# Two normalised inputs of an attention stage move from VectorE to ScalarE, with their shifts made by GpSimd

**Profile.** How to read it: one execution, slowest core, us unless ns; L and a number is a source line. 1 busy time by engine, 2 the same in 40 slices (tenths; PEclk the granted TensorE clock), 3 DMA queues, 4 the chain that set the end, 5 groups by cost and what they waited for, 6 DMA issues and landing times. The chain is left out here.

```text
span 2456.2 us, 35764 instructions
## 1 busy us (share of the span) xinstructions
PE 1920.1 (78%) x10252; PEld 1469.4 (60%) x10253; DVE 1676.1 (68%) x3193; ACT 1185.9 (48%) x2021; POOL 1483.1 (60%) x1118
## 2 busy tenths in 40 slices
PE   6787878796979787876599999907877784799970
PEld 2445454554555554644499999904655664699970
DVE  1789898989899898985644444436734897644438
ACT  2776767777777767773222222226632441111112
POOL 1799999898989898984133333335622420355532
PEclk9797979797989888887699999958987896799995
DMA  4111111111111010112411111142000014122226
GB/s 125 36 35 40 36 40 35 40 35 41 37 38 38 29 45 31 44 36 82 165 48 47 48 48 47 41 139 77 9 18 11 9 35 163 44 70 70 68 66 191
DMA packets 76781, 138.63 MB, mean 56 GB/s; under 512 B 10370, under 2 KB 47874, under 8 KB 75859
## 3 DMA queue, kind: packets, MB, share of 16 engines
q1 hardware_dynamic: 62994, 99.67, 12.3%
q0 software_dynamic: 13632, 37.24, 4.9%
HBM read 104.86 MB, written 32.01 MB: 56 GB/s over the span
## 5 line engine op out<-in xcount | busy, mean ns | idle before, releaser
L779 DVE TENSOR_TENSOR_SCAN a_hs<-a_dA,a_carry,a_hs 128x512 f32<-128x512 f32 x512 | 628.9, 1267 | 78.2 <-POOL a_hs L396 38.7
L396 POOL TENSOR_TENSOR a_hs<-a_u,a_b_bc 128x1024 f32<-128x1024 f32 x258 | 626.4, 2431 | 0.4
L921 PE MATMUL a_h_ps<-k_ident,a_hs 128*128 128x128 f32 x2064 | 326.6, 307 | 147.1 <-DVE a_acc L742 79.1
L921 PEld LDWEIGHTS a_h_ps<-k_ident,a_hs 128*128 128x128 f32 x2064 | 268.0, 158 | 270.8 <-DVE a_acc L742 75.5
L551 ACT ACTIVATE a_dA<-a_delta,a_a_neg 128x512 f32<-128x512 f32 x512 | 350.8, 688 | 31.2 <-DVE a_hs L779 29.3
L408 POOL TENSOR_TENSOR a_acc<-a_acc,a_part 128x512 f32<-128x512 f32 x242 | 317.7, 1313 | 59.7 <-ACT a_part L565 58.7
L565 ACT ACTIVATE a_part<-a_h_ps,a_c_tok 128x512 f32<-128x512 f32 x242 | 165.9, 686 | 193.6 <-PE a_h_ps L921 186.4
L1221 POOL DMA_INDIRECT expert_rows<-m0e_ys,k_pair x71 | 79.1, 1114 | 232.4 <-DVE m0e_ys L1277 217.9
L855 PE MATMUL a_fx<-a_hT,a_w_x 128*128 128x512 f32 x432 | 201.9, 599 | 2.2 <-ACT a_halo L487 1.4
L742 DVE SCALAR_TENSOR_TENSOR a_acc<-a_h_ps,a_c_tok,a_acc 128x512 f32<-128x512 f32 x242 | 176.1, 728 | 30.7 <-PE a_h_ps L921 30.7
L1287 DVE TENSOR_TENSOR m0e_hT<-m0e_gs,m0e_u 128x512 f32<-128x512 f32 x70 | 48.2, 689 | 190.9 <-ACT m0e_gs L1240 190.9
(11 more groups left out here) (420 smaller groups left out, 3793.2 us busy)
## 6 DMA issues: line engine op xcount, KB each, us to landing
a_b_bc<-b_rows SPq DMA_DIRECT2D x132, 256.0 KB, 3.1
c_y<-expert_rows SPq DMA_DIRECT2D x16, 512.0 KB, 5.7
q_y<-expert_rows SPq DMA_DIRECT2D x16, 512.0 KB, 5.9
norm_rows<-a_x SPq DMA_DIRECT2D x9, 512.0 KB, 3.2
m0w_up<-in_m_up SPq DMA_DIRECT2D x1, 4096.0 KB, 12.5
m0w_gate<-in_m_gate SPq DMA_DIRECT2D x1, 4096.0 KB, 22.4
m0w_down<-in_m_down SPq DMA_DIRECT2D x1, 4096.0 KB, 31.9
c_xl<-in_L_attn_x SPq DMA_DIRECT2D x8, 512.0 KB, 3.5
```

Source lines behind the costliest of these rows:

```text
L396: pool.tensor_tensor(hs[n % NBUF][:, half, :], u[s][:, half, :], b_bc[:, n % NBUF:n % NBUF + 1, :].broadcast_to([P, 2, T]), ALU.mult).then ...
L779: dve.tensor_tensor_scan(hs[k][:, c, :], dA[c][:], hs[k][:, c, :], carry[:, hf, c, n:n + 1], ALU.mult, ALU.add).then_inc(s_scan, 1)
L921: last = pe.transpose(hT_ps[j % 2][:, c * P:(c + 1) * P], hs[(n - 1) % NBUF][:, c, j * P:(j + 1) * P], ident[:])
```

**Starting point.**

- time, median of three runs: 2460.2 us (2458.91 to 2461.51)
- the profiled execution: 2457.92 us, span 2456.2 us
- busy in the span: PE, DVE, ACT, POOL: 78%, 68%, 48%, 60%
- start of the shifted scores (`p_sh`), iterations 3 and 10: 1918.8 and 2040.27 us
- the same, iterations 5, 6, 7, 8, 9: 1959.20, 1978.65, 1998.19, 2014.26, 2027.07 us
- GpSimd, 128x4 product `r_nb` (L2118, L2129), mean: 198 and 516 ns

**Reference program.**

```python
# x: [2, 2048, 256]
x = x + _layernorm(_L1_attn_ref(_layernorm(x), ...))       # "l" turn, apply, r, residual
h = _layernorm(x)                                          # input of the fourth block
ln1_out = (h - mu) * rsqrt(var + EPS) * ln1_weight + ln1_bias
q, k, v = split(ln1_out @ qkv_weight.T)                    # pair attention: 2 tokens of the other axis
probs = softmax(where(causal, q @ k.T * scale, min))
hidden_after_attn = h + (probs @ v) @ proj_weight.T
ln2_out = _layernorm(hidden_after_attn, ln2_weight, ln2_bias)
logits = ln2_out @ router_weight.T
```

**Modification.** ScalarE makes the inputs n1 (pair attention) and n2 (router) as scale times x plus bias; GpSimd, beside the power, negates the means and multiplies them by the inverse deviation. In ScalarE's list n2 stands after the first applied copy, n1 at the end of the iteration. VectorE loses both, and waits for GpSimd's result before its own normalisation `a4`.

```diff
@@ -2004,6 +2004,10 @@
         r_nb = [m.sb(f"r_nb{s}", [P, 2 * Q]) for s in range(2)]
         x_st = m.sb("x_st", [P, 2 * Q, 6])
         x_v = [m.sb(f"x_v{s}", [P, 2, B, Q]) for s in range(2)]
+        x_neg = m.sb("x_neg", [P, B, Q])
+        x_sh = [m.sb(f"x_sh{s}", [P, B, Q]) for s in range(2)]
+        h_neg = m.sb("h_neg", [P, B, Q])
+        h_sh = [m.sb(f"h_sh{s}", [P, B, Q]) for s in range(2)]
         n1 = [m.sb(f"n1{s}", [P, 2 * Q, D]) for s in range(2)]
         nT = m.sb("nT", [P, DC, T])
         qkv = [m.sb(f"qkv{s}", [P, Q, D + 4 * KV]) for s in range(2)]
@@ -2044,6 +2048,7 @@
         s_sc = m.sem("r_scaled")
         s_x = m.sem("new_x")
         s_v2 = m.sem("x_stats")
+        s_xp = m.sem("x_powers")
         s_fin = m.sem("x_scale")
         s_n = m.sem("normed_p")
         s_q = m.sem("qkv_psum")
@@ -2055,6 +2060,7 @@
         s_o = [m.sem(f"proj{b}") for b in range(B)]
         s_h = m.sem("hidden")
         s_hv = m.sem("hidden_stats")
+        s_hp = m.sem("hidden_powers")
         s_r2 = m.sem("hidden_scale")
         s_n2 = m.sem("normed_r")
         s_rst = [m.sem(f"rows_stored{s}") for s in range(2)]
@@ -2102,6 +2108,8 @@
             RS = per.RS[:].rearrange("p (b t) -> p b t", b=B)
             RS2 = per.RS2[:].rearrange("p (b t) -> p b t", b=B)
             R2 = per.R2[:].rearrange("p (b t) -> p b t", b=B)
+            MVv = per.MV[:].rearrange("p (b t) v -> p b t v", b=B)
+            MV2v = per.MV2[:].rearrange("p (b t) v -> p b t v", b=B)
             pool.wait_ge(s_rowc, B)
             for n in range(N + LATE_R):
                 if has(n):
@@ -2119,8 +2127,14 @@
                 if has(n - 1):
                     U = n - 1
                     pool.wait_ge(s_v2, U + 1)
-                    pool.tensor_tensor(RS[:, :, U * Q:(U + 1) * Q], x_v[U % 2][:, 0], half2, ALU.pow)
-                    pool.tensor_tensor(RS2[:, :, U * Q:(U + 1) * Q], x_v[U % 2][:, 1], half2, ALU.pow).then_inc(s_fin, 1)
+                    if U:
+                        pool.wait_ge(s_fin, U)
+                    t = slice(U * Q, (U + 1) * Q)
+                    pool.tensor_tensor(RS[:, :, t], x_v[U % 2][:, 0], half2, ALU.pow).then_inc(s_xp, 1)
+                    pool.tensor_tensor(RS2[:, :, t], x_v[U % 2][:, 1], half2, ALU.pow).then_inc(s_xp, 1)
+                    pool.tensor_scalar(x_neg[:], MVv[:, :, t, 0], -1.0, None, ALU.mult).then_inc(s_xp, 1)
+                    pool.wait_ge(s_xp, 3 * (U + 1))
+                    pool.tensor_tensor(x_sh[U % 2][:], RS2[:, :, t], x_neg[:], ALU.mult).then_inc(s_fin, 1)
                 if has(n) and has(n - LATE_P - 1):
                     s = n % 2
                     pool.wait_ge(s_mv, n + 1)
@@ -2130,7 +2144,13 @@
                 if has(n - LATE_P - 1):
                     U = n - LATE_P - 1
                     pool.wait_ge(s_hv, U + 1)
-                    pool.tensor_tensor(R2[:, :, U * Q:(U + 1) * Q], h_v[U % 2][:], half2, ALU.pow).then_inc(s_r2, 1)
+                    if U:
+                        pool.wait_ge(s_r2, U)
+                    t = slice(U * Q, (U + 1) * Q)
+                    pool.tensor_tensor(R2[:, :, t], h_v[U % 2][:], half2, ALU.pow).then_inc(s_hp, 1)
+                    pool.tensor_scalar(h_neg[:], MV2v[:, :, t, 0], -1.0, None, ALU.mult).then_inc(s_hp, 1)
+                    pool.wait_ge(s_hp, 2 * (U + 1))
+                    pool.tensor_tensor(h_sh[U % 2][:], R2[:, :, t], h_neg[:], ALU.mult).then_inc(s_r2, 1)
 
         @block.scalar
         def _(act):
@@ -2146,6 +2166,12 @@
             def copy_applied(U, b):
                 act.wait_ge(s_l, B * U + b + 1)
                 act.activation(halves(r[U % 2][:])[:, b, :], l_ps[:].rearrange("p k d -> p (k d)"), ACT.Copy).then_inc(s_lc, 1)
+
+            def normal(out, U, src, rstd, shift):
+                for q, t in enumerate(tiles(U)):
+                    last = act.activation(out[:, q, :], src[:, t, :], ACT.Identity, scale=rstd[:, t:t + 1],
+                                          bias=shift[:, q // Q, q % Q:q % Q + 1])
+                return last
 
             act.wait_ge(s_row, 1)
             for b in range(B):
@@ -2162,6 +2188,11 @@
                     if n >= 2:
                         act.wait_ge(s_x, n - 1)
                     copy_applied(n, 0)
+                if has(k):
+                    act.wait_ge(s_r2, k + 1)
+                    if k >= 2:
+                        act.wait_ge(s_rst[k % 2], 32 * (k // 2))
+                    normal(n2[k % 2], k, per.H, per.R2, h_sh[k % 2]).then_inc(s_n2, 1)
                 if has(n - 1):
                     act.wait_ge(s_rs, n)
                     s = (n - 1) % 2
@@ -2199,6 +2230,9 @@
                 if has(p):
                     act.wait_ge(s_sh, p + 1)
                     act.activation(ex[:], sh[:], ACT.Exp, scale=float(HD) ** -0.5).then_inc(s_ex, 1)
+                if has(p + 1):
+                    act.wait_ge(s_fin, p + 2)
+                    normal(n1[(p + 1) % 2], p + 1, x, per.RS2, x_sh[(p + 1) % 2]).then_inc(s_n, 1)
 
         @block.vector
         def _(dve):
@@ -2297,14 +2331,6 @@
                     residual(u)
                 if has(n) and has(o):
                     row_stats(n)
-                if has(k):
-                    dve.wait_ge(s_r2, k + 1)
-                    if k >= 2:
-                        dve.wait_ge(s_rst[k % 2], 32 * (k // 2))
-                    normal(n2[k % 2], k, per.H, per.MV2, per.R2).then_inc(s_n2, 1)
-                if has(p + 1):
-                    dve.wait_ge(s_fin, p + 2)
-                    normal(n1[(p + 1) % 2], p + 1, x, per.MV, per.RS2).then_inc(s_n, 1)
                 if has(p):
                     dve.wait_ge(s_qc, Q * (p + 1))
                     for q in range(Q):
@@ -2317,6 +2343,7 @@
                     c_sc = mark(dve.tensor_reduce(out=sc[:].rearrange("p a b -> p (a b)"),
                                                   in_=prod[:].rearrange("p a k (h d) -> p (a k h) d", d=HD), axis=AX.X, op=ALU.add))
                 if has(o):
+                    dve.wait_ge(s_fin, o + 1)
                     c_a4 = mark(normal(a4, o, x, per.MV, per.RS))
                 if has(p):
                     dve.wait_ge(s_d, c_sc)
```

**Predicted.** VectorE bounds the early iterations, the ScalarE-TensorE chain with delayed nT copies iterations 8 to 10. Plus 14 us there, 1 us in 6 and 7, minus 4 us in 2 to 5, plus 1 us last: plus 12 us, 2471 us, range 2463 to 2479.

**Effect.** Run time went up by 0.78%.

| | before | after |
|---|---|---|
| time, median of five runs | 2460.2 us (2457.9 to 2463.14) | 2479.04 us (2473.54 to 2484.72) |
| ratio to before | | 1.0078, 95% interval 1.0063 to 1.0093 |
| the profiled execution, and its span | 2457.92, 2456.2 us | 2473.54, 2471.7 us |
| the stage, from the row copies (`p_row`) to the first weight transfer of the next phase | 1868.88 to 2065.10 us: 196.2 us | 1863.42 to 2080.35 us: 216.9 us |

The kernel became slower. The stage itself is 20.7 us longer. The profiled execution of after is one of the short ones: it reached the stage 5.5 us earlier than that of before, in code that the change does not touch, so its span grew by 15.5 us only. The phases behind the stage took 391.1 and 391.4 us.

A forecast was written before the change was run, and what follows sets the result against it.

The forecast's parts named there:

- VectorE's relief, and who binds: Stage loop: VectorE full in iterations 5 to 7, ScalarE-TensorE chain nearly as long in 8 to 10; two groups leave VectorE, 1.37 us each.
- When nT starts: ScalarE's nT copies, behind both new groups in iterations 8 to 10: start at 6.1 us after the scores instead of 1.0 us.
- From nT to the next scores: Iterations 8 to 10: 11.05 us from nT to the projection's end, 0.76 us to the next shift; 17.9 us per iteration, was 12.8.
- Iterations 6 and 7: The delayed r scale and nT eat what VectorE saves there: about 1 us more in sum.
- Iterations 2 to 5 and the last router input: VectorE binds in iterations 2 to 5, giving back about 1 us each, 4 us; the last router input costs 1 us more.
- The sum: Whole program: all terms of the stage together make it 12 us slower.
- the forecast of 14 us: Iterations 8 to 10: the later nT copies cost some 4.5 to 5 us in each, 14 us together.
- The way to the other side: VectorE binds iterations 2 to 7, short ones lose only 3 us each: about 5 us faster, 2455 us; chance 0.07 (over 0.2% faster).

**Why the direction was right and the size was not.**

**The main cause.** The change put ScalarE's two new groups of activations ahead of the copies of nT, the transposed input of the queries, keys and values (q), which the chain from one iteration's scores to the next runs through. ScalarE works its list in order, so in iterations 9 and 10 nT started 5.8 us after the shifted scores instead of 1.0 and 1.5 us, in iteration 8 7.7 us instead of 2.4 us, and the three iterations took 21.06, 19.79 and 20.13 us instead of 16.08, 12.80 and 13.20 us: 18.9 of the stage's 20.7 us. With the same work left on ScalarE and GpSimd, but the router input moved behind nT and the pair input ahead of the exponentials, the program took 2446.4 us, 0.9946 of before, where the change as made has 1.0078. So it is the place that costs, not the work. For the program's time the router input weighs more: alone on ScalarE at the change's place it gave 1.0107, the pair input alone 1.0015; moving the router input alone brought the change to 1.0005. But the pair input's place behind the exponentials is not free. With only the router input moved, iterations 9 and 10 still took 17.31 and 17.19 us, 4.5 and 4.0 us more than before; the sum came out even because iterations 5 to 7 were 9.8 us shorter than before.

**VectorE's relief, and who binds: right.** The prediction took VectorE as full in iterations 5 to 7 and the chain through ScalarE and TensorE as nearly as long in 8 to 10. After the change VectorE was busy for 10.24 us of the 19.80 us of iteration 9, and waited up to 9.24 us at a time for keys and values. What it saved was worth nothing there.

**When nT starts: right in iterations 9 and 10.** Predicted 6.1 us after the scores, measured 5.8. In iteration 10 the pair input was done at 2.47 us (2.6 predicted), the router input ran from 3.82 us on (4.0 predicted), and each group took 2.06 to 2.07 us. In iteration 8, where the scaling of the applied tiles stands ahead of nT as well, nT started at 7.7 us. Negation and product on GpSimd took 0.23 and 0.21 us, the power 1.04 us. The Trainium skill, in ScalarE: Activation LUTs, section What ACT_TABLE_LOAD costs, gives about 280 ns + 0.833 ns per element for an activation with a per-partition bias and says that each pointer operand adds about 93 ns, so here once more for the scale; an estimate from that page is 586 ns for 256 elements with both scale and bias as pointers, and the trace agrees, with means of 585 and 589 ns.

**From nT to the next scores: mis-sized, the step that failed.** The prediction carried 11.05 us from the start of nT to the end of the projection over from a row of before, taken at the full clock, and so came to 17.9 us per iteration. Measured in iteration 10 were 13.69 us, and 20.13 us for the iteration. TensorE stood idle for 1.48 and 2.83 us while it waited for ScalarE, the granted clock of the iteration fell from 1.00 to 0.75, and the first q products took 2.90 us instead of 1.53 us. With otherwise unused matmuls in those gaps, few enough to hold nothing up, the clock stayed at 1.00, the term was 11.04 us, iterations 9 and 10 took 17.47 us, and the whole program 1.005 of before. So the sum was right, 0.4 us on the long side, for a clock that the delay itself took away; filling the gaps gave back 6.6 of the 18.9 us of iterations 8 to 10. The Trainium skill, in TensorE: Matmul & The Clock Gate, section What's actually happening, says that "the default state is throttled, and activity releases the throttle"; the trace agrees, with 1.00 when the gaps were filled and 0.74 to 0.76 when they were not.

**Iterations 6 and 7: mis-sized the same way.** About 1 us more was predicted, 4.8 us were measured (3.4 and 5.0 us in the traces of the two kernels with added matmuls, which are the change itself up to iteration 7). In iteration 6 VectorE waited 3.25 us instead of 1.28 us for the delayed scaling of the applied tiles, as the prediction said. But TensorE also waited 3.31 us for nT instead of 1.34 us, the granted clock went from 1.00 to 0.85, and from the first q product to the second copy of q, k and v 6.55 us passed instead of 3.74 us. With the router input alone moved behind nT the two iterations took 17.65 and 17.10 us instead of 22.70 and 21.09 us, so it was this group's place that cost them. How much of it the clock took was read from the two traces only; the filling matmuls were not tried in these iterations.

**Iterations 2 to 5 and the last router input: right in sum.** Predicted were 4 us back, about 1 us in each iteration, and 1 us more at the end. From the row copies to the exponentials of iteration 5 the stage took 86.03 us instead of 90.57, 4.5 us less, and its end 1.55 us more. The division was not as predicted: iteration 4 took 1.08 us more and iteration 5 3.85 us less. In the two kernels with added matmuls the same stretch took 86.4 and 85.6 us, but iteration 5 of it 21.2 us each time instead of 19.5 us: the sum is firm, the share of one iteration is not.

**The sum.** Predicted were plus 12 us, which makes 2472 us of 2460.2, and as the forecast 2471 us, up to 2479 us; the stage grew by 20.7 us and the median is 2479.04 us. In iterations 8 to 10 the forecast of 14 us became 18.9, in 6 and 7 that of 1 us became 4.8: the two make 8.7 us, which is the whole miss in the stage, as the other two misses, half a microsecond each, cancel. The way to the other side, that VectorE binds and keeps what it saves, came true only when the groups were put elsewhere in ScalarE's list.

**What to carry to other kernels.**

Work that moves to an engine with idle time is placed in a list that runs in order: look up which instruction follows it, and whether another engine waits for that one; put the new work where the engine waits for something late (here ahead of the exponentials, and between nT and the q copies), not ahead of a copy that feeds the chain. When a delay leaves TensorE idle inside a loop, the durations of the matmuls behind the gap may not be carried over from the old trace: read the granted clock of a stretch with similar gaps.

**What the runs showed of the hardware.**

TensorE ran slower behind short gaps. With the pair input alone on ScalarE, iteration 10 had gaps of 1.49 us ahead of the transposes and 0.92 us behind them, and the first q products took 2.90 us, at a granted clock of 0.81 for the iteration; with one gap of 1.21 us ahead of the same products, in the kernel with both groups moved, they took 1.53 us at 1.00 in iteration 10, but 2.90 us in iteration 9, at 0.88. What TensorE had done in the iterations before differs between the two; which part of it decides was not tried, nor were these gaps filled in either kernel.

A power of -0.5 on GpSimd took 1.01 to 1.04 us (medians, with the change) for the 128x4 tiles of the pair and router inputs, five times the 0.20 to 0.23 us of a product or a negation of such a tile. For the scale of the applied tiles the same power took up to 1.95 us in the first iterations; why was not tried.
